# A transformer block in fp32: the last batch in two halves of tokens, the output products of the last two batches as plain fp32, the last-but-one batch normalised on VectorE

### What does this kernel compute?

```python
xn = _ln(x, ln_w, ln_b)
q = xn @ Wq + bq
k = xn @ Wk + bk + (1.0 - src_mask) * -1000000.0
q = softmax(q.reshape(b, t, h, dh), axis=-1)
k = softmax(k.reshape(b, t, h, dh), axis=1)
v = ((xn @ Wv + bv) * src_mask).reshape(b, t, h, dh)
att = einsum('bnhd,bnhl->bhdl', k, v)
y = einsum('bnhd,bhdl->bnhl', q, att).reshape(b, t, d)
emb_out = (silu(emb) @ W_emb + b_emb)[:, None, :]
scale, shift = split(emb_out, 2, axis=2)
hh = _ln(y, ln2_w, ln2_b) * (1.0 + scale) + shift
hh = silu(hh) @ W_out + b_out
return x + hh
```

### What does the change do?

- VectorE normalises y of batch B - 2 (`second_last_yhat`), between its `shift_q` calls; TensorE transposes it before q instead of after k times v.
- The output products of batches B - 2 and B - 1 take `h` and `wo_raw` unsplit, as plain fp32 matmuls (`project_out_full`); the splits of h of these batches are gone, and with them GpSimd's `rest_of_h` for both.
- The copy of the output of batch B - 3 by ScalarE and its addition by GpSimd are gone; VectorE adds it from PSUM as for other batches.
- The last batch goes through division, statistics, root, normalising, transposes, tanh, gate and products in two halves of two token tiles.
- TensorE places the products of batches B - 3 and B - 2 between these pieces. Banks and semaphores follow.

```diff
         LAST_Y_BANKS = [1, 2, 3, 4]
-        O_BANKS_THIRD_LAST, O_BANKS_SECOND_LAST = [5, 0], [1, 5]
-        O_BANKS_LAST = [2, 3, 4, 0]
+        O_BANKS_THIRD_LAST, O_BANKS_SECOND_LAST = [5, 0], [1, 2]
+        LAST_YT_BANKS = [[6, 7], [3, 4]]
+        O_BANKS_LAST = [6, 7, 3, 4]
...
@@ -370,12 +370,20 @@
                                                lhsT=qT[:, c, tokens(t)], rhs=att[:, c, :], start=True, stop=True)
                     ins.then_inc(y_mm, 1)
 
-            def project_out_half(b, banks=O_BANKS, h_hi=h_hi, h_lo=h_lo):
-                for t in (2 * b, 2 * b + 1):
-                    ins = split_product(bank[banks[b]][:, (t % 2) * D:(t % 2 + 1) * D],
-                                        lambda c: (h_hi[:, c, tokens(t)], h_lo[:, c, tokens(t)]),
-                                        lambda c: (wo_hi[:, c, :], wo_lo[:, c, :]))
-                ins.then_inc(o_mm, 1)
+            def project_out_tile(t, bank_of_half):
+                return split_product(bank[bank_of_half][:, (t % 2) * D:(t % 2 + 1) * D],
+                                     lambda c: (h_hi[:, c, tokens(t)], h_lo[:, c, tokens(t)]),
+                                     lambda c: (wo_hi[:, c, :], wo_lo[:, c, :]))
+
+            def project_out_half(b, banks=O_BANKS):
+                project_out_tile(2 * b, banks[b])
+                project_out_tile(2 * b + 1, banks[b]).then_inc(o_mm, 1)
+
+            def project_out_full(out_ap, t, h):
+                for c in range(C):
+                    ins = nc.tensor.matmul(out_ap, lhsT=h[:, c, tokens(t)],
+                                           rhs=wo_raw[:, c, :], start=c == 0, stop=c == C - 1)
+                return ins
 
             def project_out(n):
                 pe.wait_ge(h_lo_ready, n * C + C)
@@ -383,29 +391,23 @@
                 for b in range(2):
                     project_out_half(b)
 
-            def last_transpose_y(n):
-                for t in range(T):
+            def last_transpose_y(n, b):
+                for t in (2 * b, 2 * b + 1):
                     pe.wait_ge(yhat_ready, n * T + t + 1)
                     for c in range(C):
-                        ins = nc.tensor.transpose(bank[YT_BANKS[c]][:, tokens(t)], y_sb[:, t, channels(c)], ident[:])
-                        if t == T - 1:
-                            ins.then_inc(yT_mm, 1)
-
-            def last_project_out(n):
-
-                for c in range(C):
-                    pe.wait_ge(h_hi_ready, n * C + c + 1)
-                    for t in range(T):
-                        o = bank[O_BANKS_LAST[t]][:, 0:D]
-                        nc.tensor.matmul(o, lhsT=h_hi[:, c, tokens(t)], rhs=wo_hi[:, c, :], start=c == 0, stop=False)
-                        nc.tensor.matmul(o, lhsT=h_hi[:, c, tokens(t)], rhs=wo_lo[:, c, :], start=False, stop=False)
-                pe.wait_ge(h_lo_ready, n * C + 1)
-                pe.wait_ge(last_h_lo_ready, 1)
-                for t in range(T):
-                    for c in range(C):
-                        ins = nc.tensor.matmul(bank[O_BANKS_LAST[t]][:, 0:D], lhsT=h_lo[:, c, tokens(t)],
-                                               rhs=wo_hi[:, c, :], start=False, stop=c == C - 1)
+                        ins = nc.tensor.transpose(bank[LAST_YT_BANKS[b][c]][:, (t % 2) * P:(t % 2 + 1) * P],
+                                                  y_sb[:, t, channels(c)], ident[:])
+                ins.then_inc(last_yT_mm, 1)
+
+            def second_last_project_out(t):
+                ins = project_out_full(bank[O_BANKS_SECOND_LAST[t // 2]][:, (t % 2) * D:(t % 2 + 1) * D], t, h_full)
+                if t % 2:
                     ins.then_inc(o_mm, 1)
+
+            def last_project_out(b):
+                pe.wait_ge(last_h_ready, b * C + C)
+                for t in (2 * b, 2 * b + 1):
+                    project_out_full(bank[O_BANKS_LAST[t]][:, 0:D], t, last_h_full).then_inc(o_mm, 1)
 
             def key_rows():
...
@@ -461,21 +463,25 @@
                 for t in range(T):
                     project_qv(i, t, False)
                 transpose_k(i, False)
+                pe.wait_ge(h_lo_ready, (i - 2) * C + C)
+                transpose_y(i - 1)
                 transpose_q(i)
                 attend_k_v(i)
-                pe.wait_ge(h_lo_ready, (i - 2) * C + C)
-                transpose_y(i - 1)
+                project_out_tile(0, O_BANKS_THIRD_LAST[0])
                 attend_q(i, False, LAST_Y_BANKS)
+                project_out_tile(1, O_BANKS_THIRD_LAST[0]).then_inc(o_mm, 1)
+                project_out_half(1, O_BANKS_THIRD_LAST)
+                pe.wait_ge(h_ready, (i - 1) * C + C)
+                pe.wait_ge(y_ready, i * T + 2)
+                second_last_project_out(0)
+                pe.wait_ge(tanh_ready, (i - 1) * C + C)
+                last_transpose_y(i, 0)
+                second_last_project_out(1)
+                last_transpose_y(i, 1)
+                second_last_project_out(2)
+                second_last_project_out(3)
                 for b in range(2):
-                    project_out_half(b, O_BANKS_THIRD_LAST)
-                pe.wait_ge(tanh_ready, (i - 1) * C + C)
-                last_transpose_y(i)
-                pe.wait_ge(h_lo_ready, (i - 1) * C + C)
-                pe.wait_ge(y_ready, i * T + 1)
-                project_out_half(0, O_BANKS_SECOND_LAST, late_h_hi, late_h_lo)
-                pe.wait_ge(late_o_copied, 2)
-                project_out_half(1, O_BANKS_SECOND_LAST, late_h_hi, late_h_lo)
-                last_project_out(i)
+                    last_project_out(b)
 
             pe.wait_ge(ident_ready, 1)
...
-            def normalise_y_with_statistics(n):
-                invert_q_sums(n, 0)
-                for t in range(T):
-                    if t < T - 1:
-                        invert_q_sums(n, t + 1)
-                    divide_y(n, t)
-                    if t:
-                        y_statistics(n, t - 1)
-                y_statistics(n, T - 1)
-
-            def last_yhat(n):
+            def second_last_yhat(n):
                 dve.wait_ge(rstd2_ready, n + 1)
                 for t in range(T):
                     nc.vector.tensor_scalar(y_sb[:, t, :], y_sb[:, t, :], mv2[:, t, 0:1], rstd2[:, t:t + 1],
                                             ALU.subtract, ALU.mult).then_inc(yhat_ready, 1)
 
-            def last_z(n, c):
-                dve.wait_ge(yT_mm, n * C + c + 1)
-                nc.vector.tensor_scalar(last_h_full[:, c, :], bank[YT_BANKS[c]][:, :], mod_scale[:, c, n:n + 1],
-                                        mod_shift[:, c, n:n + 1], ALU.mult, ALU.add).then_inc(z_ready, 1)
-
-            def last_rest_of_h(n, c):
-                dve.wait_ge(h_hi_ready, n * C + c + 1)
-                nc.vector.tensor_tensor(h_lo[:, c, :], last_h_full[:, c, :], h_hi[:, c, :].bitcast(F32),
-                                        ALU.subtract).then_inc(last_h_lo_ready, 1)
-
-            def last_add_out(n, t):
-                dve.wait_ge(o_mm, n * 2 + t + 1)
-                ins = nc.vector.tensor_tensor(x_all[:, n, t, :], bank[O_BANKS_LAST[t]][:, 0:D], x_all[:, n, t, :], ALU.add)
-                if t % 2:
-                    ins.then_inc(out_ready, 1)
+            def last_divide_and_average(n, b):
+                tiles = (2 * b, 2 * b + 1)
+                for t in tiles:
+                    invert_q_sums(n, t)
+                for t in tiles:
+                    divide_y(n, t)
+                for t in tiles:
+                    dve.wait_ge(y_ready, n * T + t + 1)
+                    ins = nc.vector.bn_stats(stats2[:, t, :], y_sb[:, t, :])
+                ins.then_inc(last_stats_ready, 1)
+                dve.wait_ge(last_stats_ready, b + 1)
+                for t in tiles:
+                    ins = nc.vector.bn_aggr(mv2[:, t, :], stats2[:, t, :])
+                ins.then_inc(last_mv_ready, 1)
+
+            def last_yhat(n, b):
+                dve.wait_ge(last_rstd_ready, b + 1)
+                for t in (2 * b, 2 * b + 1):
+                    nc.vector.tensor_scalar(y_sb[:, t, :], y_sb[:, t, :], mv2[:, t, 0:1], rstd2[:, t:t + 1],
+                                            ALU.subtract, ALU.mult).then_inc(yhat_ready, 1)
+
+            def half_tokens(b):
+                return slice(b * S // 2, (b + 1) * S // 2)
+
+            def last_z(n, b):
+                for c in (1, 0):
+                    dve.wait_ge(last_yT_mm, b + 1)
+                    if c == 0:
+                        dve.wait_ge(last_tanh_ready, b * C + 1)
+                    nc.vector.tensor_scalar(last_h_full[:, c, half_tokens(b)], bank[LAST_YT_BANKS[b][c]][:, 0:S // 2],
+                                            mod_scale[:, c, n:n + 1], mod_shift[:, c, n:n + 1],
+                                            ALU.mult, ALU.add).then_inc(last_z_ready, 1)
+
+            def last_gate(b):
+                for c in range(C):
+                    dve.wait_ge(last_tanh_ready, b * C + c + 1)
```

(121 more changed lines are left out.)

### Where does the old version spend its time?

The page is one execution under the profiler, slowest core; times in us unless marked ns, Lnnn a source line. Parts: engine busy times, 40 slices in busy tenths (PEclk is TensorE's granted clock), DMA queues, the critical chain, the costliest instruction groups (busy, mean ns, idle before and its releaser), DMA issues.

```text
span 179.6 us, 3429 instructions
## 1 busy us (share of the span) xinstructions
PE 163.9 (91%) x1042; PEld 142.4 (79%) x1042; DVE 149.6 (83%) x429; ACT 107.8 (60%) x223; POOL 78.2 (44%) x97
## 2 busy tenths in 40 slices
PE   0799989999999999999999999999999999991792
PEld 0455878889988898889888998999898987980592
DVE  2486989966899979998999899988995898487893
ACT  3344482357847685668668765967396828863240
POOL 4271507244337632673367246723672063009520
PEclk9999999999999999999999999999999999998589
DMA  5797354410000140005000400040002000000206
GB/s 168 191 331 283 124 190 155 168 56 13 5 0 2 42 139 0 0 0 175 0 0 0 175 0 0 0 171 5 0 0 117 0 0 0 0 4 2 101 16 234
DMA packets 6599, 12.86 MB, mean 72 GB/s; under 512 B 1575, under 2 KB 2742, under 8 KB 6590
## 3 DMA queue, kind: packets, MB, share of 16 engines
q1 hardware_dynamic: 6590, 12.76, 20.5%
HBM read 8.56 MB, written 4.19 MB: 71 GB/s over the span
## 4 chain that ended last, share of the span: by engine, by line
PE 84%; DVE 9%; issue 1%; POOL 1%; DMA 1%; ACT 1%; SPq 1%; DVEq 0%; POOLq 0%
PE bank L258 16%; PE bank L260 15%; PE bank L259 15%; PE bank L369 8%; PE bank L357 7%; PE bank L348 4%; PE bank L340 4%; PE bank L329 3%; PE bank L282 3%; DVE y_sb L611 3%; PE bank L439 2%; PE bank L425 1%; PE bank L301 1%; PE bank L416 1%; PE bank L273 1%
## 5 line engine op out<-in xcount | busy, mean ns | idle before, releaser
L938 POOL TENSOR_TENSOR h_lo<-h_full,h_hi 128x512 fp32r<-128x512 f32 x12 | 15.5, 1295 | 28.1 <-ACT h_hi L826 28.1
L258 PE MATMUL bank<-wqv_hi,xT_hi 128*128 128x512 f32 x64 | 25.6, 399 | 0.4 <-DVE wqv_lo L668 0.4
L260 PE MATMUL bank<-wqv_hi,xT_lo 128*128 128x512 f32 x64 | 25.3, 396 | 0.0
L259 PE MATMUL bank<-wqv_lo,xT_hi 128*128 128x512 f32 x64 | 25.2, 394 | 0.0
L913 POOL TENSOR_SCALAR var<-mv 128x4 f32<-128x4 f32 x16 | 5.7, 356 | 44.3 <-DVE mv L504 44.2
L933 POOL TENSOR_TENSOR x_all<-x_all,bo_all 128x1024 f32 (+1 forms) x8 | 19.5, 2434 | 10.5 <-DVE xhat L527 9.9
L791 ACT ACTIVATE k_exp<-k_exp,k_neg_max 128x512 f32<-128x512 f32 x16 | 11.6, 724 | 16.4 <-DVE k_neg_max L540 16.0
L796 ACT ACTIVATE q_exp<-q_exp 128x256 f32<-128x256 f32 x32 | 13.4, 417 | 12.8 <-DVE q_exp L549 11.9
L547 DVE TENSOR_REDUCE q_max<-bank 128x8 f32<-128x256 f32 x32 | 13.4, 418 | 4.9 <-PE bank L260 4.7
L915 POOL TENSOR_TENSOR rstd<-var,minus_half 128x4 f32<-128x4 f32 x16 | 16.7, 1045 | 1.3
L527 DVE TENSOR_SCALAR xhat<-x_all,mv,rstd 128x256 f32<-128x256 f32 (+1 forms) x32 | 15.0, 533 | 1.5 <-POOL rstd L915 1.5
(11 more groups left out here) (127 smaller groups left out, 432.1 us busy)
## 6 DMA issues: line engine op xcount, KB each, us to landing
x_all<-in_x SPq DMA_DIRECT2D x7, 512.0 KB, 3.4
out<-x_all SPq DMA_DIRECT2D x7, 512.0 KB, 2.8
mask_raw<-in_mask_BxSx_fk SPq DMA_DIRECT2D x8, 256.0 KB, 3.5
w_emb<-in_L_cond_W_emb SPq DMA_DIRECT2D x1, 1024.0 KB, 7.3
x_all<-in_x SPq DMA_DIRECT2D x2, 256.0 KB, 2.7
out<-x_all SPq DMA_DIRECT2D x2, 256.0 KB, 2.1
wk_raw<-in_L_cond_Wk SPq DMA_DIRECT2D x1, 256.0 KB
wqv_raw<-in_L_cond_Wq SPq DMA_DIRECT2D x1, 256.0 KB, 3.4
```

The costliest lines, as they stand in the source:

```text
L258: nc.tensor.matmul(out_ap, lhsT=s_hi, rhs=m_hi, start=c == 0, stop=False)
L259: nc.tensor.matmul(out_ap, lhsT=s_hi, rhs=m_lo, start=False, stop=False)
L260: ins = nc.tensor.matmul(out_ap, lhsT=s_lo, rhs=m_hi, start=False, stop=c == C - 1)
L938: nc.gpsimd.tensor_tensor(h_lo[:, c, :], h_full[:, c, :], h_hi[:, c, :].bitcast(F32), ALU.subtract).then_inc(h_lo_ready, 1)
```

### How fast was the old version?

| | |
|---|---|
| median of 3 runs | 183.62 us (182.4 to 184.03) |
| the profiled execution, its own time | 181.41 us |
| its span in the profile | 179.6 us |
| TensorE (PE) busy, share of the span | 163.9 us, 91% |
| VectorE (DVE) busy | 149.6 us, 83% |
| ScalarE (ACT) busy | 107.8 us, 60% |
| GpSimd (POOL) busy | 78.2 us, 44% |
| mean granted TensorE clock | 0.979 of full speed |

### Did it help?

The edit saved 3.7% of the run time.

The changed kernel takes 176.41 us (median of 10 runs, 175.23 to 177.09); the kernel before takes 183.35 us beside it (10 runs, 181.98 to 184.03). The ratio is 0.963, 95% interval 0.959 to 0.966, so the change is worth about 6.9 us. The profiled execution took 176.88 us.

What follows compares the result with a forecast made beforehand. A chain through one batch was taken to set the end, with TensorE the limit behind it. Gains of 4.3 and 1.5 us, and TensorE's work ending 5.8 us earlier, led to 177.9 us, range 176.0 to 180.6.

Steps and rivals of the forecast that it cites:

- the two mechanisms: In the last step: ending VectorE's contention with GpSimd gains about 4.3 us; halving the batch brings the first root forward, 1.5 us.
- two sums: Last step: the chain ahead of TensorE loses 4.3 and 1.5 us; TensorE's own work puts the end 5.8 us earlier.
- The first term, contention: VectorE's normalising of the last y: without GpSimd's splitting and adding, two tiles take about 0.8 us, a gain of about 4.3 us.
- The second term, an earlier first root by halving: Last batch: halving brings the first root forward from 163.6 us to about 162, counted as 1.5 us.
- TensorE as the limit behind it: From about 159 us: split products 2.1 us, transposes 1.1, fp32 products 7.3, waits some 1.5; ends near 171.0 us.
- the second sum: TensorE's work from about 159 us ends near 171.0; the last tiles' adds began at 175.71 before, so 5.8 us earlier.
- The waits: TensorE's waits in the last step, from about 159 us, put at some 1.5 us.
- the clock would stay near full: TensorE in the last step: with only short gaps the granted clock stays near full, split products at 0.12 us each.
- The price at the start: Moving VectorE's work ahead of the last q costs up to 0.9 us at the start, included in the forecast times.

### Why was the prediction right, and which of its terms were too small?

The forecast was 177.9 us, 5.7 us less than before; the kernel takes 176.41 us, 6.9 us less. The direction and the two mechanisms held; no single term explains the 1.2 us between them. The forecast reached its gain by two sums, one of what the chain ahead of TensorE loses (4.3 + 1.5 us) and one of TensorE's own work, and both gave 5.8 us. The traces show 6.4 us by the profile that the forecast was read from and 7.0 us by a second one; where the difference lies is told term by term below.

**Main cause.** In the kernel before, VectorE's normalising of the last y took 5.17 us for four tiles, because GpSimd ran beside it; ending this contention is the largest part of the gain. With GpSimd's work alone put behind it, the same four operations took 1.38 us, though the kernel gained only 1.3 us, as the work then met the gates (2.71 us for two instead of 1.29) and kept TensorE waiting for 2.13 us. With GpSimd's work taken away (plain fp32 products for batch B - 2, batch B - 3 added by VectorE, the last batch still whole) the kernel took 179.11 us against 183.69 us: ratio 0.975, interval 0.971 to 0.978, 4.6 us of the 6.9; counted on the traces, from the main loop's first product to the last addition, it was 2.9 to 3.5 us of 6.4 to 7.0, about half. On the trace of that run the contention itself is 3.8 us (5.16 to 1.38). Useless work for GpSimd, added to the changed kernel, brought the stretching back, 2.10 us for two operations instead of 0.73, and cost 0.5 to 0.9 us of time.

The Trainium skill says why, in "SBUF — State Buffer", section "Who interferes with whom": a VectorE operation in a 2-port mode, which tensor_scalar can enter, shares a pair of ports with GpSimd, and whichever issues first holds it for its whole instruction. The traces agree as far as they go: four operations of GpSimd took 5.1 us and VectorE's four 5.16 us beside them. The same section of the Trainium skill says that a VectorE operation with two SBUF inputs contends with a GpSimd instruction that reads SBUF; the gates are such, and took 2.71 us for two beside GpSimd against 1.29 without. By the same section of the Trainium skill, one SBUF input at most, outside those modes, should not contend: the modulation from PSUM took 1.22 us for two beside GpSimd's useless work and 1.21 without.

**The first term, contention.** I expected two tiles in 0.8 us and a gain of 4.3 us; two tiles take 0.70 us, a gain of 4.5 us. Right, read from a row of the same operation on the same shape elsewhere (median 0.407 us).

**The second term, an earlier first root by halving, was somewhat too small.** I counted 1.5 us; from the main loop's first product to the normalising it is 145.8 us before and 143.75 after, 2.0 us less. With the change in place and the last batch whole again it was 145.2 us, so halving gives 1.5 us of this, as counted, and 0.5 us comes without it. That half microsecond shows in GpSimd's rows: with four columns in both, its addition and root took 0.44 and 1.36 us where VectorE's gates ran beside them (before), and 0.19 and 1.01 us where the gates had been done (the last batch whole).

**What halving is worth in all.** With the last batch whole again the kernel took 179.54 us (ratio 0.976 against 0.963), so halving is worth 2.5 to 3.1 us. Beyond the earlier start it saves a pause of TensorE that the forecast had not priced: with the batch whole TensorE stood for 2.33 us and then ran its last eight products in 5.41 us at a mean granted clock of 0.68; with halves they take 3.62 us at 1.00. Filling the pause with four useless products kept the clock at 1.00 and brought them to 3.72 us, and the kernel from 179.54 to 178.06 us (0.976 to 0.972 by the ratios, whose intervals overlap, so the size of this part in the time is not settled). This pause is in the whole-batch variant of the changed kernel; the kernel before had its own, told below.

**TensorE as the limit behind it, and its clock.** By the second sum TensorE's end was to come 5.8 us earlier; by the traces it came 6.4 us earlier. An fp32 product of 256 columns was estimated at 0.46 us from rows of 128 columns; the last eight took 3.62 us, 0.45 each. The waits were put at 1.5 us and came to 1.0 us (0.21 and 0.76): most of the 0.6 us. That the clock would stay near full was right: it was 1.00 over the last step (152 to 172.2 us), against 0.86 before (152 to 180 us). Before, it fell to about half in and after TensorE's waits for the stretched normalising, and the twelve products that followed came every 0.21 us instead of 0.12, 1.1 us in all. The forecast takes the kernel before by one profile; in a second profile of it the half clock lasted longer and the same part took 0.6 us more, so that against it the change gives 7.0 us. That is luck of the profile and no step of the reasoning. The Trainium skill ("TensorE: Matmul & The Clock Gate", section "What's actually happening") puts it as "the default state is throttled, and activity releases the throttle"; the run with useless products agrees, 1.00 where the same products without them had 0.68.

**The price at the start.** I allowed up to 0.9 us for moving work of VectorE ahead of the last q. The transposes of q came 0.6 us later (135.5 us after the main loop's first product, 134.9 before), and the divisions 0.4 us later.

**What stays open.** The traces, counted from the main loop's first product to the last addition, give 6.4 or 7.0 us, by which of two profiles of the kernel before is taken. The run with GpSimd's work taken away gained 4.6 us in time but 2.9 to 3.5 us in that count. The difference lies ahead of the main loop, where the start varied by 1.7 us between profiles; why the medians of the kernels should differ in it was not tried. Nor were the plain fp32 products of the last batch, and the normalising of batch B - 2 on VectorE, tried alone.

### What carries over to other kernels?

When a VectorE operation on SBUF takes three or four times what the same shape takes elsewhere in the trace, look at what GpSimd does at that moment before looking at the operation; if the pair sits on the chain that sets the end, remove GpSimd's work, or move it to where nothing waits (moving alone gained 1.3 us here, removing 4.6). In a last step with nothing beside it, cut the batch so that TensorE always has products left while the other engines prepare the next: here a pause of 2.33 us cost itself and then, in three runs of four, a lower clock in what followed (eight products in 5.41 instead of 3.62 us). A plain fp32 product costs more TensorE time than three split ones (0.43 to 0.45 against 0.36 us for 256 columns), and can still be the better choice where the splitting would sit on the chain or disturb another engine; here it was tried together with other parts of the change, not alone.

### What did the runs show of the hardware that I had not expected?

- Moving GpSimd's work without removing it gained 1.3 us where the normalising alone gained 3.8: the contention went to the gates (1.29 to 2.71 us for two), and TensorE waited for the split. It went both ways: GpSimd's two additions took 3.43 us beside the gates, and 2.58 us beside the normalising.
- The clock can fall behind a pause or in it. In the changed kernel with the last batch whole, the pause of 2.33 us had 1.00 and the 5.4 us behind it 0.68; with GpSimd's work put behind the normalising, TensorE had a first stretch of waiting (0.46 of 3.20 us busy) at 1.00, then 1.3 us of transposes at 1.00, and the second wait, of 2.1 us, was at 0.53. It did not fall in every run: of four runs with the batch whole one had a mean clock of 1.000, the others 0.989 to 0.990.
- A reciprocal root on GpSimd took 0.70 us for two columns, 1.01 us for four, and 1.36 us for four where it began beside VectorE's gates.
